# Three of the last head's 16 rows fetched by SyncE and ScalarE, one DMA per token, instead of GpSimd's gathers

## The diff under test

Three of the last head's 16 rows per token (SIDE = 3) leave GpSimd's list: it issues 13 gathers for that head, in groups of 5, 4 and 4. VectorE writes the three row numbers as columns, TensorE transposes them (3 partitions of 128 tokens), VectorE scales them to byte addresses. SyncE reads them into registers, 32 at a time, and issues a DMA of 1 KB per token for two of the rows. ScalarE does so for the third, 8 tokens in each of 16 turns. Both write one buffer, `side`, that TensorE reads in the last group of the last head; the next tile's fetches wait for that read. To have the row numbers by turn 20, the similarities, keys and pairs of the next tile move to earlier turns, and the queries of the attention to later ones.

```diff
+SIDE_HEAD = H - 1
+SP_ROWS = 2
+ACT_ROWS = 1
+SIDE = SP_ROWS + ACT_ROWS
+SIDE_GROUPS = ((SIDE, 8), (8, 12), (12, TOPK))
+ROW_BYTES = 2 * D * 4
+LOADED = 32
...
+def pool_groups(h):
+    return SIDE_GROUPS if h == SIDE_HEAD else ROW_GROUPS
...
-        T_SIMS = (8, 9, 14, 15)
-        T_MORE_QUERIES = (12, 13)
-        T_KEYS = (8, 10, 16, 18)
-        T_PAIRS = (12, 20)
+        T_SIMS = (8, 9, 11, 13)
+        T_MORE_QUERIES = (20, 21)
+        T_KEYS = (8, 10, 12, 14)
+        T_PAIRS = (12, 16)
+        T_SIDE = 20
+        T_FETCHES = (0, 1, 2, 4, 5, 6, 7, 8, 9, 10, 11, 12, 15, 16, 17, 18)
...
+        def fetch(queue, kind, t, j, q0, q1, landed):
+            _, picks = nc.values_load_multi_w_load_instructions(
+                side_at[j:j + 1, t.p, q0:q1], engines=(kind,), min_val=0, ...
+            for q in range(q0, q1):
+                queue.dma_start(side[q:q + 1, j, :].bitcast(U8),
+                                table_bytes[bass.ds(picks[q - q0], ROW_BYTES)].unsqueeze(0)).then_inc(landed, 16)
...
+            def side_rows(t):                                   # SyncE
+                sp.wait_ge(side_ready, t.n + 1)
+                sp.wait_ge(side_done, t.n + 1)
+                sp.sem_inc(side_go, 1)
+                for j in range(SP_ROWS):
+                    for q0 in range(0, P, LOADED):
+                        fetch(sp, mybir.EngineType.SP, t, j, q0, q0 + LOADED, sp_landed)
...
             with sp.Fori(0, TILES // 2 - 2) as i:
                 load_after(Tile(i + 1, 0))
                 store(Tile(i, 0))
+                side_rows(Tile(i + 1, 0))
                 load_after(Tile(i + 1, 1))
                 store(Tile(i, 1))
+                side_rows(Tile(i + 1, 1))
...
-                    for group, (j0, j1) in enumerate(ROW_GROUPS):
+                    for group, (j0, j1) in enumerate(pool_groups(h)):   # GpSimd
                         for j in range(j0, j1):
                             pool.indirect_dma_start(
...
+                if SIDE_HEAD // QUAD == d:                      # VectorE, pair_weights
+                    V.tensor_scalar(side_f[:, :], row_f[:, SIDE_HEAD % QUAD, 0:SIDE],
+                                    float(SIDE_HEAD * NKEY * NKEY), None, ALU.add).then_inc(side_cols, 1)
...
+            def side_addresses(t):                              # VectorE, turn 20
+                dve.wait_ge(side_psum, t.n + 1)
+                V.tensor_scalar(side_at[:, t.p, :], ps_hid[0:SIDE, 0, :], float(ROW_BYTES), None,
+                                ALU.mult).then_inc(side_ready, 1)
...
+            def fetch_some(t, n):                               # ScalarE
+                if n == 0:
+                    act.wait_ge(side_ready, t.n + 1)
+                    act.wait_ge(side_done, t.n + 1)
+                    act.sem_inc(side_go, 1)
+                each = P * ACT_ROWS // len(T_FETCHES)
+                j, q = divmod(n * each, P)
+                fetch(act, mybir.EngineType.Activation, t, SP_ROWS + j, q, q + each, act_landed)
...
+                    if turn in T_FETCHES: fetch_some(t, T_FETCHES.index(turn))
                     if group == NG - 1:
                         copy_kv(t, h)
...
+                if j1 == TOPK and h == SIDE_HEAD:               # TensorE, weigh
+                    pe.wait_ge(sp_landed, (t.n + 1) * (16 * P * SP_ROWS))
+                    pe.wait_ge(act_landed, (t.n + 1) * (16 * P * ACT_ROWS))
+                    for j in range(SIDE):
+                        ins = mm(acc, diag[:, b, j, :], side[:, j, :], start=False, stop=False)
+                    ins.then_inc(side_done, 1)
...
+            def turn_side(t):                                   # TensorE, turn 20
+                pe.wait_ge(side_cols, t.n + 1)
+                T.transpose(ps_hid[0:SIDE, 0, :], side_f[:, :], ident[:, :]).then_inc(side_psum, 1)
```

More of the change, by code:

```diff
@@ L11 @@
 U32 = mybir.dt.uint32
+U8 = mybir.dt.uint8
 I32 = mybir.dt.int32
@@ L180, in build @@
         rows = sb("rows", [P, SLOTS, TOPK, 2 * D])
+        side = sb("side", [P, SIDE, 2 * D])
+        side_f = sb("side_f", [P, SIDE])
+        side_at = sb("side_at", [SIDE, 2, P], U32)
+        table_bytes = table.bitcast(U8).flatten()
         diag = sb("diag", [P, 2, TOPK, P])
@@ L256, in build @@
         rows_landed = [sems(f"rows_landed{h}_", NG) for h in range(H)]
+        side_cols = sem("side_cols")
+        side_psum = sem("side_psum")
+        side_ready = sem("side_ready")
+        sp_landed = sem("sp_landed")
+        act_landed = sem("act_landed")
+        side_done = sem("side_done")
+        side_go = sem("side_go")
         pool_go = sem("pool_go")
@@ L319, in build @@
         block = ctx.enter_context(nc.Block())
+        def fetch(queue, kind, t, j, q0, q1, landed):
+            _, picks = nc.values_load_multi_w_load_instructions(
+                side_at[j:j + 1, t.p, q0:q1], engines=(kind,), min_val=0, max_val=(H * NKEY * NKEY - 1) * ROW_BYTES,
+                skip_runtime_bounds_check_because="it is made of two keys' numbers and a head's")
+            for q in range(q0, q1):
+                queue.dma_start(side[q:q + 1, j, :].bitcast(U8),
+                                table_bytes[bass.ds(picks[q - q0], ROW_BYTES)].unsqueeze(0)).then_inc(landed, 16)
         @block.sync
@@ L345, in _ @@
             load_after(Tile(0, 0))
+            side_rows(Tile(0, 0))
             load_after(Tile(0, 1))
+            side_rows(Tile(0, 1))
             with sp.Fori(0, TILES // 2 - 2) as i:
@@ L349, in _ @@
                 store(Tile(i, 0))
+                side_rows(Tile(i + 1, 0))
                 load_after(Tile(i + 1, 1))
                 store(Tile(i, 1))
-            for i in range(TILES // 2 - 2, TILES // 2):
-                store(Tile(i, 0))
-                store(Tile(i, 1))
+                side_rows(Tile(i + 1, 1))
+            for p in range(2):
+                store(Tile(TILES // 2 - 2, p))
+                side_rows(Tile(TILES // 2 - 1, p))
+            for p in range(2):
+                store(Tile(TILES // 2 - 1, p))
             for p in range(2):
@@ L638, in step @@
                         if turn == T_SUMS: f_adjacency(nxt)
-                        for q in range(4):
-                            if turn == T_KEYS[q]: keys_first(nxt, q)
-                            if turn == T_KEYS[q] + 1: keys_rest(nxt, q)
                         for d in range(2):
@@ L650, in step @@
                                 pair_weights(nxt, d)
+                        if turn == T_SIDE: side_addresses(nxt)
+                        for q in range(4):
+                            if turn == T_KEYS[q]: keys_first(nxt, q)
+                            if turn == T_KEYS[q] + 1: keys_rest(nxt, q)
                 own.restart()
@@ L671, in begin @@
                     pair_weights(t, d)
+                side_addresses(t)
                 own.restart()
@@ L863, in begin @@
                 f_queries(t, 1, 1)
-                f_queries(t, 2, 4)
-                f_queries(t, 3, 5)
                 for d in range(2):
@@ L870, in begin @@
                             diagonals(t, 0, group)
+                f_queries(t, 2, 4)
+                f_queries(t, 3, 5)
                 own.restart()
@@ L913, in weigh @@
                 slot, b = h % SLOTS, h % 2
-                j0, j1 = ROW_GROUPS[group]
+                j0, j1 = pool_groups(h)[group]
+                first, last = pool_groups(h)[0][0], TOPK - 1
                 if group == 0:
@@ L920, in weigh @@
                 acc = ps_kv[b][:, 0:2, :].rearrange("p a b -> p (a b)")
+                if j1 == TOPK and h == SIDE_HEAD:
[4 more added lines that the diff above has]
+                    ins.then_inc(side_done, 1)
                 for j in range(j0, j1):
-                    ins = mm(acc, diag[:, b, j, :], rows[:, slot, j, :], start=j == 0, stop=j == TOPK - 1)
+                    ins = mm(acc, diag[:, b, j, :], rows[:, slot, j, :], start=j == first, stop=j == last)
                 if j1 == TOPK:
@@ L979, in f_queries @@
                     if not first:
-                        pe.wait_ge(sim_used, t.n * 4 - 1 + part)
+                        pe.wait_ge(q_copied, t.n * 4 - 1 + part)
                 else:
-                    pe.wait_ge(sim_used, t.n * 4 + part - 1)
+                    pe.wait_ge(sim_used, t.n * 4 + part + 1)
                 w = wq_pk_sb if part < 2 else wq_sb
@@ L989, in similarities @@
             def similarities(t, q):
-                pe.wait_ge(q_copied, t.n * 4 + (2, 2, 3, 4)[q])
+                if q < 2:
+                    pe.wait_ge(q_copied, t.n * 4 + 2)
+                else:
+                    pe.wait_ge(sim_used, t.n * 4 + q - 1)
                 for side in range(2):
@@ L995, in similarities, with t_wo @@
                 ins.then_inc(sim_ready, 1)
-            def t_wo(t):
+            def turn_side(t):
+                pe.wait_ge(side_cols, t.n + 1)
+                T.transpose(ps_hid[0:SIDE, 0, :], side_f[:, :], ident[:, :]).then_inc(side_psum, 1)
```

(15 more changed lines are left out.)

## What the kernel has to compute

```python
scores, idx = jax.lax.top_k(sim, PK_TOPK)
index = (idx[0][..., :, None] + (idx[1] * NUM_KEYS)[..., None, :]).reshape(b, n, HEADS, 256)
score = (scores[0][..., :, None] + scores[1][..., None, :]).reshape(b, n, HEADS, 256)
final_scores, pk_idx = jax.lax.top_k(score, FINAL_TOPK)          # 16 of 256
indices = jnp.take_along_axis(index, pk_idx, axis=-1)
kv_scores = jax.nn.softmax(final_scores, axis=-1)
...
ind = indices + (arange(HEADS) * NUM_KV)[None, None, :, None]
k = jnp.einsum('bnhk,bnhkd->bnhd', kv_scores, keys_table[ind])
v = jnp.einsum('bnhk,bnhkd->bnhd', kv_scores, values_table[ind])
# causal attention of q = (x @ Wq) over k and v within the graph, then @ Wo
```

## Baseline

| what | before |
|---|---|
| median of 3 runs | 10360.0 us (10357.75 to 10381.9) |
| the profiled execution | 10359.3 us, span 10357.1 us |
| GpSimd busy | 7775.2 us (75%) |
| TensorE busy | 6773.4 us (65%) |
| VectorE busy | 4336.3 us (42%) |
| ScalarE busy | 3679.5 us (36%) |
| DMA queue of the gathers | 393216 packets, 1074.27 MB, 36.1% of 16 engines' span |
| DMA queue of SyncE | 32000 packets, 13.45 MB, 0.5% |

### One profiled run, no edit

How to read it: one execution, slowest core, us unless ns; L and a number is a source line. 1 busy time by engine, 2 the same in 40 slices (tenths; PEclk the granted TensorE clock), 3 DMA queues, 4 the chain that set the end, 5 groups by cost and what they waited for, 6 DMA issues and landing times.

```text
span 10357.1 us, 101225 instructions
## 1 busy us (share of the span) xinstructions
PE 6773.4 (65%) x26176; PEld 5458.2 (53%) x26176; DVE 4336.3 (42%) x20426; ACT 3679.5 (36%) x12801; POOL 7775.2 (75%) x8209
## 2 busy tenths in 40 slices
PE   5666666666666666666666666666666666666665
PEld 4555555555555555555555555555555555555554
DVE  4434434344343443443434434344344343443432
ACT  3333333333333333333333333333333333333332
POOL 6777777777777777777777777777777777777776
PEclk7777877877778788787887888888878888888887
DMA  3333333333333333333333333333333333333333
GB/s 97 106 106 107 107 106 106 107 106 107 106 107 107 106 107 106 107 107 106 107 106 106 107 106 107 107 106 107 106 107 106 106 107 106 106 107 106 106 106 90
DMA packets 425909, 1095.71 MB, mean 106 GB/s; under 512 B 143104, under 2 KB 162688, under 8 KB 425216
## 3 DMA queue, kind: packets, MB, share of 16 engines
q0 software_dynamic: 393216, 1074.27, 36.1%
q1 hardware_dynamic: 32000, 13.45, 0.5%
HBM read 1082.99 MB, written 4.19 MB: 105 GB/s over the span
## 4 chain that ended last, share of the span: by engine, by line
POOL 75%; issue 24%; DVE 0%; PE 0%; POOLq 0%; DMA 0%; ACT 0%; DVEq 0%; ACTq 0%
POOL rows L388 75%; POOLq L384 0%; PE ps_kv L904 0%; DMA rows<-in_table_dram,row_idx 0%; POOLq L385 0%; PE ps_sim L904 0%; PE ps_c L904 0%; PE ps_hid L904 0%; POOLq L382 0%; DVE hid_e L608 0%; POOLq L393 0%; DVE apart L538 0%; DVE row_f L541 0%; PE ps_at L904 0%; DVE left L476 0%
## 5 line engine op out<-in xcount | busy, mean ns | idle before, releaser
L388 POOL DMA_INDIRECT rows<-in_table_dram,row_idx x8192 | 7771.2, 949 | 2539.9 <-issue 2531.4
L904 PE MATMUL ps_kv<-rows,diag 128*128 128x256 f32 x16384 | 5447.7, 498 | 3532.3 <-DMA rows<-in_table_dram,row_idx 3530.9
L904 PEld LDWEIGHTS ps_kv<-rows,diag 128*128 128x128 f32 x16384 | 3988.4, 252 | 4663.8 <-DMA rows<-in_table_dram,row_idx 2406.3
L725 ACT ACTIVATE diag<-ident,row_w 128x128 f32<-128x128 f32 x8192 | 2544.3, 391 | 84.5 <-issue 76.5
L420 DVE TENSOR_TENSOR at_sm<-ps_at,causal 128x256 f32<-128x256 f32 x256 | 108.7, 425 | 2471.9 <-PE ps_at L904 2471.9
L742 ACT ACTIVATE at_p<-at_sm,at_negmax 128x128 f32<-128x128 f32 x512 | 201.3, 394 | 1539.6 <-DVE at_negmax L422 1539.6
L731 ACT COPY kv_sb<-ps_kv 128x256 f32<-128x256 f32 x512 | 189.5, 370 | 1288.7 <-PE ps_kv L904 1288.7
L737 ACT COPY kT_sb<-ps_at 128x256 f32<-128x256 f32 x256 | 95.4, 372 | 1090.9 <-PE ps_at L934 1090.9
L752 ACT COPY at_oT_sb<-ps_at 128x256 f32<-128x256 f32 x256 | 93.9, 367 | 1010.9 <-PE ps_at L904 1010.9
L411 DVE SCALAR_TENSOR_TENSOR ln_c<-ln_r,ln_ve 128x1 f32<-128x1 f32 x256 | 56.2, 220 | 858.2 <-ACT ln_r L712 858.2
L538 DVE TENSOR_TENSOR apart<-ps_pair,top_place 128x640 f32<-128x640 f32 (+1 forms) x256 | 355.7, 1389 | 15.6
(11 more groups left out here) (146 smaller groups left out, 6201.8 us busy)
## 6 DMA issues: line engine op xcount, KB each, us to landing
rows<-in_table_dram,row_idx POOLq DMA_INDIRECT x8192, 2.8
x_in<-in_x_dram SPq DMA_DIRECT2D x64, 64.0 KB, 1.9
out_dram<-out_sb SPq DMA_DIRECT2D x64, 64.0 KB
adj_in<-in_adj_dram SPq DMA_DIRECT2D x64, 32.0 KB
wq_pk_sb<-in_wq_pk_dram SPq DMA_DIRECT2D x1, 512.0 KB, 4.6
keys_sb<-in_keysT_dram SPq DMA_DIRECT2D x2, 256.0 KB, 5.8
wq_sb<-in_wq_dram SPq DMA_DIRECT2D x1, 512.0 KB, 6.5
wo_sb<-in_wo_dram SPq DMA_DIRECT2D x1, 512.0 KB, 7.3
```

What stands on the lines that cost most here:

```text
L388: pool.indirect_dma_start(out=rows[:, slot, j, :], out_offset=None, in_=table, in_offset=bass.IndirectOffsetOnAxis(ap=row_idx[:, t.p, h, j ...
L725: ins = A.activation(diag[:, h % 2, j, :], ident[:, :], ACT.Copy, scale=row_w[:, t.p, h, j:j + 1])
L904: return T.matmul(out, lhsT, rhs, start=start, stop=stop)
```

## Forecast, written ahead of the run

GpSimd was taken to bound the kernel: 10360 - 241 us for 192 fewer gathers, plus a few us for longer hand-overs, gave 10,125 us. Range: 8 times in 10 between 10,105 and 10,700 us.

## On the chip

The edit saved 2.3% of the run time.

The changed kernel takes 10128.89 us (median of 4 runs, 10127.85 to 10131.02) against 10359.35 us before (median of 4 runs too): ratio 0.9773, 95% interval 0.9756 to 0.979, or 230 us less.

A forecast was written before the change was run, and what follows sets the result against it.

The forecast's parts named there:

- the number of gathers times their pace: On GpSimd: 192 gathers fewer over 64 tiles, at 1.253 us each with idle time, save 241 us, all on the chain.
- longer hand-overs: Between engines, with GpSimd still setting the pace: a few us added to 10360 - 241, giving 10,125 us.
- the start and the end: The kernel's start and the 40 us behind the last gather: both stay much as they are.
- SyncE's rows: SyncE's queue: 256 single-row DMAs a tile at 0.52 us take 133 us, expected just to fit under 156.6 us.
- a read of an address: On SyncE: 256 register reads a tile, priced by no row; about 18 us left, or 0.07 us each.
- The way to the other side: SyncE: 0.65 us a row, 166 us fetches plus 5 us hand-over set the tile; about 11,030 us; slower by over 0.3%: 0.37.
- ScalarE's 128 fetches: On ScalarE: some 67 us a tile, with 57.4 us busy making 124 us, mostly filling waits.
- its slack: TensorE waits 3530.9 us for rows, 55 us a tile, so later copies by ScalarE have some slack.
- The moved turns: Key and pair turns moved: no visible cost, as the choices still come before GpSimd needs them.

## Looking back

### Why the prediction was right, and which term was mis-sized

**What sets the time.** The prediction put the time at the number of gathers times their pace: 192 fewer at 1.253 us, 241 us less, 10,125 us. The changed kernel took 10128.89 us against 10359.35 before. The main cause of the gain is that GpSimd issues 8000 gathers in place of 8192: its gathers and the idle time before them fell from 10266.1 to 10035.7 us in the profiled executions, 230.4 us, where the spans fell by 227.8 and the medians by 230.5. With all else of the change in place and only the 192 gathers put back, the kernel took 10364.55 us, against 10358.5 for the kernel before beside it. With the 192 gathers gone and nothing fetched in their place it took 10122.15 us. The pace is read from one gather's start to the next one's start (1.25 us), not from the gather's own duration (0.95 us). The Trainium skill ("Perfetto Trace Analysis", GPSIMD Engine Instruction) says to time GpSimd's instructions "by the start-to-start spacing of consecutive instructions"; this trace agrees: 192 x 0.949 would give 182 us, the spacing gives 241, and the gathers and their idle time fell by 230.4.

**What came off it.** The prediction took a few us (about 6) off the gain for longer hand-overs, and left the start and the end as they were. No hand-over held a gather up: after the first, no gather had more than 0.33 us of idle time before it. Of the 240.6 us, 10.2 went to gathers 1.3 ns slower (1.2545 in place of 1.2532 us) and 2.6 to a longer end (44.7 us behind the start of the last gather, 42.1 before). So this term stood for a cost of another kind, and that the total came within 4 us is in part luck. The kernel that gathers 125 rows and fetches nothing had 1.0 ns a gather less, so the fetches make most of the slower pace. By what way they do it wasn't tried.

**SyncE's rows: the mis-sized term.** The prediction took 0.52 us a row, from two transfers in SyncE's queue before that were 0.52 us apart, plus up to 0.07 us for a read of an address: with 133 us and 18 us it expected SyncE just to fit under a tile of 156.6 us. Measured, a row costs a median of 0.322 us from one DMA to the next (0.228 us of it the DMA, 0.029 us a register move) and a block of 32 addresses 2.13 us to read (0.067 us each): 256 x 0.322 + 8 x 2.13 = 99.5 us, and the timeline shows 100. The 0.52 us were two transfers of whole tiles, not the pace of the queue: there the DMA itself took 0.333 us, and a register operation of 0.043 us stood before the next. The 0.07 us a read was the room left over and not a price; that the reads came to 0.067 us is luck. The fit was called tight; SyncE had some 52 us a tile to spare, 37 of waiting for TensorE to let the buffer go and 15 for the output that it stores.

**The way to the other side.** The prediction's rival was a row of 0.65 us, by which SyncE would set the tile. The mechanism is real, as the kernel that issues each of SyncE's DMAs twice shows: 184 us of fetches and 7 us from the last issue to the next block's first, 191 us a tile, 12333.67 us in all, with SyncE on 78% of the chain. The price was wrong: at 0.39 us a row, reads included, the change stands clear of it. By the same hand-over an estimate of the limit is (156.6 - 7) / 256 = 0.58 us a row; what would happen near it wasn't tried.

**ScalarE and TensorE.** ScalarE's 128 fetches were put at 67 us a tile; the trace has 16 reads of 0.723 us and 128 DMAs at a median of 0.304 us, 50.5 us a tile (55.3 from each read's start to the end of its last DMA). Its busy time was 58.5 us in a window of one tile, 57.4 before, and TensorE still waited 2913.1 us for rows (3530.9 before), so its slack shrank from 55 to 45.5 us a tile and was not used up, as the prediction had it. Most of that shrinkage is not the fetches': with the gathers cut and nothing fetched it was 47.8 us. The moved turns, which were put at nothing, cost little: in that kernel, which keeps them, the gathers took 2.5 us more than 8000 at the pace before.

### What to carry to other kernels

Where one engine's instruction count sets the time, count what leaves it at start-to-start spacing, and hold what comes in against a budget per period for each engine that takes it over: issue time, reads and the hand-over of the buffer. Work can be far dearer on the engine that takes it and still be a gain: a row costs SyncE 0.39 us, and GpSimd 1.2545 / 128 = 0.0098 us, but SyncE's time was free. What overruns the budget sets the time: SyncE's 100 us under a tile of 156.6 cost about nothing (all fetches together about 7 of 10,129 us), and 184 with 7 of hand-over made the tile 191.

### What the runs showed of the hardware

- A DMA of one 1 KB row with a register address was issued on SyncE every 0.322 us and on ScalarE every 0.304 us (medians), faster than the 0.52 us between the two transfers of a tile's inputs in the trace before. The Trainium skill ("DMA: Bandwidth & Descriptors", SWDGE vs HWDGE vs iDMA) says that hardware-made descriptors, those of DMAs from SyncE and ScalarE, set up faster than GpSimd's software ones. An issue took 0.32 against 1.25 us here, but one of GpSimd's brings 128 rows and one of SyncE's a single row, so no run here compares the two at equal work.
- Reading addresses into registers took 0.067 us each in blocks of 32 (2.13 us) and 0.090 us in blocks of 8 (0.723 us).
- SyncE's row DMAs made (64768 - 32000) / 16384 = 2 packets each, a gather 384000 / 8000 = 48. 16,384 of them took SyncE's queue from 0.5% to 1.2% of the engines' span, and with these and ScalarE's 8,192 the gathers were on average 1.0 ns slower than without any fetch. With SyncE's DMAs doubled a gather still took 949 ns.
